# The first attention's ternary pieces only ahead of eight-matmul products, and pair weights requested two pairs ahead

## The chip, the cores and the metric

The kernel runs on all 8 cores of one Trainium2 chip, one launch, each core on its own one of eight sequences of 2048 tokens; the cores don't talk to each other. The metric is the device time in microseconds of the slowest core.

## The reference: what is computed

Two layers of a pre-norm transformer, each an attention and a feed-forward network, on x of 8 x 2048 x 1024. Cut to what matters here:

```python
x = x + attn0(layernorm(x))   # softmax attention, 16 heads of 64, Wqkv 3072x1024, Wo
x = x + ffn0(layernorm(x))    # gelu, W1 4096x1024 and W2 1024x4096, both made ternary
x = x + attn1(layernorm(x))   # second-order Taylor features, causal
x = x + ffn1(layernorm(x))    # gated, silu, int weights / 127

def _ternary(w):
    scale = max(mean(abs(w)), 1e-8)
    return clip(round(w / scale), -1, 1)
```

## The kernel before

A start block normalises x, projects keys and queries of the first pair of heads and the values of the first eight heads, and bounds the scores of the first pair. Then one long block runs the five engines' programs: first attention (`attn_pe`, `attn_act`, `attn_dve`, `attn_pool`, `attn_sp`), its output projection, ffn0, second attention, ffn1.

**The first attention** goes over 8 pairs of heads and, in each, 4 chunks of 512 queries: 32 blocks, block b = 4 * pair + chunk. A block has 16 steps (one tile of 128 keys each). In a step TensorE makes the scores of the step after next (two matmuls into S, L692), then the values of this one (two matmuls into G[b % 2], L709); ScalarE makes the exponential between (L797), with a bound NEGC per pair instead of a running maximum. The other half of G is free in the block, and TensorE uses it for **fills**: pieces of the next pair's preparation, handed out step by step (`fill`). The list FILL says which fills a block has; j counts them in a block:

- K and Q: one product of eight matmuls each (L729), a 512-token chunk of the next pair's keys or queries, with weights in WKP and WQP. K0, K1, K2 stand in a pair's first block; K3, Q0, Q1 in the second; Q2, Q3 in the third.
- V: one product of eight matmuls (L738), the values of 128 tokens for the later heads, in pairs 0 to 3: one in the third block, three in the fourth.
- NK and NQ: one matmul each, sums of squares of keys or queries; NK in the third block, NQ in the fourth.
- GB: the last fill of a pair, one matmul that spreads the bound to all partitions (L752); it comes behind three empty turns. ScalarE needs its read-out for the next pair's NEGC (L801 to L805).
- T (blocks 7 and 23): the mean of the absolute weights of W1 or W2. B (block 28): the bias through the output weights.

A fill's result stands in G until VectorE reads it out (`take_fill`: L263 for K, L260 for Q, L872 for V, L875 and L877 for NK and NQ maxima, L881 for GB) and counts f_ev. TensorE waits before fill j until fill j - 2 is read out (two halves), and before the first values of a block until all fills of the block before are, since they lie in the accumulator that these values take. In the third block without V the order of fills is NK0, Q2, NK1, Q3, NK2, NK3, with V it is NK0, Q2, NK1, Q3, NK2, V, NK3; in the fourth with V it is NQ0, V, NQ1, V, NQ2, NQ3, V, GB (block 7: T, V, NQ0, V, NQ1, NQ2, V, NQ3, GB), without V NQ0 to NQ3 and GB.

**VectorE** runs an order written out by hand: at the start of a block it takes out the accumulator of the block before (L840), normalises the one three blocks back (L850, L851), then alternates fills and **ternary pieces** (`ternary`). W1 and W2 come in 32 slabs of 128 x 1024 each, twice: first a sum of absolute values (one piece per slab, L815), then after T a comparison in two pieces per slab (L828 into TMP, L831 into WTB, which GpSimd stores as bf16 for ffn0). PIECES says how many pieces a block has (2 to 8); they are spread evenly over the gaps between its fills.

**GpSimd** (`attn_pool`) issues the transfers: three slab buffers, slab n + 3 when slab n is done; the store of a compared slab; at slab SLABS[4 * pair], which is the first of that pair's blocks, the weights of the next pair (`load_pair`: 256 KB each of keys' and queries' after the cast to bf16), and at pair 4 the output weights WO0 (2 MB after the cast). Ahead of the pair's weights it waits until all fills of the pair before are multiplied, as the buffers WKP and WQP are two each. SyncE's queue carries the denominators, not touched here.

Of the kernel before, what the change touches and what calls it, by code (L numbers as in the profile page):

```python
# [85 lines left out]
def build_program(T=2048):  # L86
# [35 lines left out]
    def sem(name):  # L122
        return st.enter_context(nc.semaphore(name))
# [154 lines left out]
    def load_pair(e, pr):  # L278
        e.dma_start(WKP[pr % 2][:, :], dram["wk0"][pr]).then_inc(d_wqk[pr % 2], 16)
        e.dma_start(WQP[pr % 2][:, :], dram["wq0"][pr]).then_inc(d_wqk[pr % 2], 16)  # L280
# [206 lines left out]
    af_mm = sem("af_mm")  # L487
# [60 lines left out]
    FILL = []  # L548
    nv = 0
    for b in range(NB):  # L550
        pr, qc = divmod(b, NT)
# [17 lines left out]
    PIECES = [(5, 5, 5, 5, 5, 5, 2, 7, 7, 7, 7, 7, 7, 7, 7, 8)[b % 16] for b in range(NB)]  # L569
# [3 lines left out]
        SLABS.append(64 * (b // 16) + min(steps, 32) + max(0, steps - 32) // 2)  # L573
    SIZE = {"K": 8, "Q": 8, "V": 8, "NK": 1, "NQ": 1, "GB": 4, "T": 1, "B": 64}

    def fills_of(pair):

        return FBASE[NT * pair]

    with ExitStack() as ps:  # L580
# [102 lines left out]
        def attn_pe(e):  # L683
# [89 lines left out]
            for b in range(NB):  # L773
                pieces = fill(b) if FILL[b] else iter(())
                total = sum(SIZE[k] for k, _ in FILL[b])
                done = 0
                for kt in range(NKT):
                    i = b * NKT + kt
                    if i + 2 < NSTEP:
                        scores(i + 2)  # L780
                    values(i)
                    want = min(total, max(total * (kt - 2) // 12, kt - 2)) if kt < 14 else total
                    while done < want:
                        next(pieces)
                        done += 1
                for _ in pieces:
                    pass
# [21 lines left out]
        def attn_dve(e):  # L809
# [28 lines left out]
            def take_out(b):  # L838
                e.wait_ge(s_pv, (b + 1) * NKT)
                e.tensor_copy(TU[b % 3][:, :], G[b % 2][:, :]).then_inc(po_ev, 1)  # L840
# [52 lines left out]
                    e.drain()  # L893

            for b in range(NB):
                nf = len(FILL[b])
                if b > 0:
                    take_out(b - 1)
                if b > 2:
                    normalize(b - 3)  # L900
                if b > 1:
                    reciprocals(b - 2)
                gaps = max(nf, 1)
                done = 0
                for j in range(gaps):

                    first = nf > 0 and FILL[b][0][0] == "T"
                    if first and j == 0:
                        take_fill(b, 0)
                    while done < PIECES[b] * (j + 1) // gaps:  # L910
                        next(tern, None)
                        done += 1
                    if j < nf and not (first and j == 0):
                        take_fill(b, j)
            for _ in tern:
                pass
# [29 lines left out]
        def attn_pool(e):  # L946
# [9 lines left out]
            for n in range(3):  # L956
                load_slab(n)
            for n in range(128):
                for pr in range(1, 7):
                    if n == SLABS[NT * pr]:  # L960
                        e.wait_ge(af_mm, fills_of(pr))
                        load_pair(e, pr + 1)
                        if pr == 4:
                            e.dma_start(WO0[:, :], dram["wo0"]).then_inc(d_wo0, 16)
                w, r = divmod(n, 64)
                if r < 32:
                    e.wait_ge(t_sum, w * 32 + r + 1)
                else:
                    m = w * 32 + r - 32
                    e.wait_ge(t_cmp, m + 1)  # L970
                    e.dma_start(slab_b(w, m % 32), WTB[m % 3][:, :]).then_inc(d_st[m % 3], 16)
                if n + 3 < 128:
                    load_slab(n + 3)
# [716 lines left out]
```

## Time and profile before

| | us |
|---|---|
| median of 3 runs | 2441.51 (2362.55 to 2622.87) |
| the profiled execution | 2351.34 |
| its span, slowest core | 2349.8 (cores 2327.6 to 2349.8) |
| first attention on that core | 113.9 to 784.7 |

One execution is profiled, on the slowest of its cores. An engine's instruction is busy time; "idle before it" is how long the engine stood still, with what released it. A row of a table of stretches has: stretch, length, busy us (instructions) of PE, weight loads, DVE, ACT and POOL, the granted clock of TensorE (1.00 is 2.4 GHz, 0.50 is 1.2 GHz), the DMA engines' busy share, GB/s. Matmuls are pipelined: one of 512 columns is shown as about 0.38 us, though they start 0.22 us apart.

### The profile page before, as it was taken

The numbers are of one execution on the slowest core, as the hardware profiler recorded it, in microseconds if no ns is written. First come the engines' busy times: TensorE is split into PE (matmuls) and PEld (weight loads), VectorE is DVE, ScalarE is ACT, GpSimd is POOL, SyncE is SP. The second block draws the span as 40 slices with busy tenths as digits, with TensorE's granted clock in tenths as the row PEclk, the third lists the DMA queues.
The fourth block names the chain that finished last, engine by engine and source line by source line (L and its number), as shares of the span: only waits on it lengthen the run. The fifth ranks groups of instructions, "written<-read, shape, count | busy, mean of one in ns | idle before, by whom it ended". The sixth has DMA issues, their size and how long they took to land.

```text
span 2349.8 us, 29476 instructions; the slowest of 8 cores (2327.6 to 2349.8 us)
## 1 busy us (share of the span) xinstructions
PE 2154.4 (92%) x9812; PEld 816.1 (35%) x9812; DVE 880.1 (37%) x1180; ACT 1113.3 (47%) x1221; POOL 173.6 (7%) x277
## 2 busy tenths in 40 slices
PE   3899899998899789999999996899997999999999
PEld 1322222222222234444444442122222444444444
DVE  3555565745566451111111154454432332111111
ACT  0387787788889424040404023688987131001100
POOL 0111111211112100000000000000000100110000
PEclk8899999999999899999999996599999999999999
DMA  8244355665445656757573502100101655774427
GB/s 98 42 130 145 104 148 142 148 167 158 122 149 168 195 132 170 145 150 146 150 144 99 100 1 46 34 29 24 38 15 36 81 85 83 108 108 72 72 41 112
DMA packets 310639, 242.86 MB, mean 103 GB/s; under 512 B 207456, under 2 KB 272992, under 8 KB 310240
## 3 DMA queue, kind: packets, MB, share of 16 engines
q0 software_dynamic: 111376, 147.87, 31.0%
q1 hardware_dynamic: 199120, 93.12, 16.0%
q8 instruction: 86, 1.41, 0.3%
q14 instruction: 57, 0.47, 0.1%
HBM read 270.83 MB, written 25.69 MB: 126 GB/s over the span
## 4 chain that ended last, share of the span: by engine, by line
PE 77%; DMA 8%; ACT 4%; DVE 3%; issue 2%; DVEq 1%; SPq 0%; POOL 0%; ACTq 0%; POOLq 0%
PE S L1496 14%; PE G L1066 9%; PE S L1054 9%; PE G L709 9%; PE G L1522 7%; PE G L1303 6%; PE S L692 5%; PE G L729 4%; PE S L1281 4%; ACT P L797 2%; PE S L1156 2%; PE G L1262 2%; DMA X<-x 2%; ACT PA L1359 2%; PE S L1022 1%
## 5 line engine op out<-in xcount | busy, mean ns | idle before, releaser
L797 ACT ACTIVATE P<-S,NEGC 128x1024 bf16<-128x1024 f32 x512 | 550.0, 1134 | 105.7 <-PE S L692 103.8
L709 PE MATMUL G<-P,V 128*128 128x512 bf16 x1024 | 323.2, 399 | 18.2 <-DVE NRED L875 17.2
L1359 ACT ACTIVATE PA<-S,CB 128x1024 bf16<-128x1024 f32 (+1 forms) x320 | 296.0, 991 | 77.4 <-PE S L1281 76.4
L692 PE MATMUL S<-QP,KP 64*128 64x512 bf16 x1024 | 206.8, 398 | 27.1 <-ACT P L797 14.6
L1534 ACT ACTIVATE MASK<-S 128x512 bf16<-128x512 f32 x96 | 57.3, 597 | 363.1 <-PE S L1496 363.1
L1054 PE MATMUL S<-XL,W1S 128*128 128x512 bf16 x1024 | 224.0, 381 | 2.6 <-DMA W1S<-w1b 2.6
L1066 PE MATMUL G<-HID,W2S 128*128 128x512 bf16 x1024 | 221.7, 379 | 4.5 <-ACT HID L1078 4.5
L1078 ACT ACTIVATE HID<-S,B 128x512 bf16<-128x512 f32 x128 | 86.9, 686 | 285.9 <-PE S L1054 285.6
L1303 PE MATMUL G<-PA,V 128*128 128x512 bf16 (+3 forms) x640 | 192.5, 387 | 28.3 <-DVE PA L1402 27.7
L1496 PE MATMUL S<-XL,WGS 128*128 128x512 bf16 x768 | 183.1, 382 | 11.1 <-DMA WUS<-wu 11.1
L1496 PE MATMUL S<-XL,WUS 128*128 128x512 bf16 x768 | 182.5, 381 | 0.0
L1522 PE MATMUL G<-HH,WDS 128*128 128x512 bf16 x768 | 166.2, 379 | 4.8 <-DMA WDS<-wd 2.5
L1549 DVE TENSOR_TENSOR HH<-MASK,S 128x512 bf16<-128x512 bf16 x96 | 66.0, 687 | 266.4 <-PE S L1496 262.2
L1054 PEld LDWEIGHTS S<-XL,W1S 128*128 128x128 bf16 x1024 | 100.5, 98 | 124.9 <-issue 5.3
L1066 PEld LDWEIGHTS G<-HID,W2S 128*128 128x128 bf16 x1024 | 99.9, 98 | 126.2 <-issue 6.3
L1281 PE MATMUL S<-Q,K 32*128 32x512 bf16 (+3 forms) x640 | 124.6, 383 | 17.7 <-ACT PA L1359 11.7
L692 PEld LDWEIGHTS S<-QP,KP 64*128 64x128 bf16 x1024 | 53.3, 93 | 248.5 <-issue 248.1
L1090 DVE SCALAR_TENSOR_TENSOR X<-G,B,X 128x512 f32<-128x512 f32 x32 | 24.0, 751 | 299.0 <-PE G L1066 299.0
L1496 PEld LDWEIGHTS S<-XL,WGS 128*128 128x128 bf16 x768 | 75.3, 98 | 102.8 <-issue 13.4
L1522 PEld LDWEIGHTS G<-HH,WDS 128*128 128x128 bf16 x768 | 74.9, 98 | 96.2 <-issue 6.2
L709 PEld LDWEIGHTS G<-P,V 128*128 128x128 bf16 x1024 | 58.9, 98 | 141.2 <-issue 141.2
L1496 PEld LDWEIGHTS S<-XL,WUS 128*128 128x128 bf16 x768 | 75.4, 98 | 91.8 <-issue 2.0
(174 smaller groups left out, 1936.5 us busy)
## 6 DMA issues: line engine op xcount, KB each, us to landing
WSL<-w POOLq DMA_DIRECT2D x128, 512.0 KB, 4.8
W1S<-w1b SPq DMA_DIRECT2D x32, 1024.0 KB, 6.9
W2S<-w2b SPq DMA_DIRECT2D x32, 1024.0 KB, 8.3
WGS<-wg POOLq DMA_DIRECT2D x12, 1024.0 KB, 10.1
WUS<-wu POOLq DMA_DIRECT2D x12, 1024.0 KB, 14.3
WDS<-wd POOLq DMA_DIRECT2D x16, 768.0 KB, 8.3
RB<-rden SPq DMA_DIRECT2D x64, 128.0 KB, 3.7
w1b<-WTB POOLq DMA_DIRECT2D x32, 256.0 KB, 4.2
```

What stands on the lines that cost most here:

```text
L692: m = e.matmul(S[:, (i % 2) * 1024 + aa * 512: (i % 2) * 1024 + aa * 512 + 512], KP[pr % 2][64 * aa:64 * aa + 64, kt * 128:(kt + 1) * 128] ...
L709: m = e.matmul(G[b % 2][:, aa * 512:(aa + 1) * 512], V0[:, v0:v0 + 128], P[i % 4][:, aa * 512:(aa + 1) * 512], start=(kt == 0), stop=(kt = ...
L729: m = e.matmul(px, WB[:, c * 128:(c + 1) * 128], x0s(c, a * 512, 512), start=(c == 0), stop=(c == NFC - 1))
L797: e.activation(P[i % 4][:, :], S[:, (i % 2) * 1024:(i % 2) * 1024 + 1024], AF.Exp, bias=NEGC[pr % 2][:, 0:1]).then_inc(s_exp, 1)
L1054: m = e.matmul(S[:, (g % 4) * 512:(g % 4) * 512 + 512], W1S[n % 3][:, c * 512 + (i % 4) * 128: c * 512 + (i % 4) * 128 + 128], XL[tc][:, c ...
L1066: m = e.matmul(G[1][:, (n % 2) * 512:(n % 2) * 512 + 512], W2S[n % 3][:, k * 128:(k + 1) * 128], HID[:, k * 512:(k + 1) * 512], start=(k = ...
L1078: e.activation(HID[:, i * 512:(i + 1) * 512], S[:, (g % 4) * 512:(g % 4) * 512 + 512], AF.Gelu, bias=B1[:, i:i + 1]).then_inc(f_gel, 1)
L1281: m = e.matmul(S[:, (i % 2) * 1024 + aa * 512 + off: (i % 2) * 1024 + aa * 512 + 512], K1[r:r + 32, t * T + kt * 128: t * T + kt * 128 + 128],
L1303: m = e.matmul(G[b % 2][:, aa * 512 + off:(aa + 1) * 512], v1_weights(kt, p, aa), P1[i % 4][:, aa * 512 + off:(aa + 1) * 512], start=(kt = ...
L1359: e.activation(P1[i % 4].rearrange("p (a f) -> p a f", a=2)[:, :, off:512], S[:, (i % 2) * 1024:(i % 2) * 1024 + 1024].rearrange("p (a f) ...
L1496: m = e.matmul(S[:, bank * 512:(bank + 1) * 512], W[n % 2][:, c * 512 + f0: c * 512 + f0 + 128], XL[2 * tch + col][:, c * 512:(c + 1) * 51 ...
L1522: m = e.matmul(G[1][:, (n % 2) * 512:(n % 2) * 512 + 512], WDS[(n // 2) % 2][:, k * 128:(k + 1) * 128], HH[k][:, (q % 2) * 512:(q % 2) * 5 ...
```

## The change

Three things, all in the first attention. A function `pieces_before(b)` puts a block's pieces, by shares, ahead of the fills that are products of eight matmuls (K, Q, V; share 3, a V far behind the first NQ share 1). In fourth blocks without V they go ahead of the first NQ (3), NQ3 (1) and GB (3). Other fills get none, and the pieces of a block stay as many as they were; T's special case goes. Second, TensorE gives out a block's turns by `total * (kt - 2) // 12` alone, without the floor of `kt - 2`, which matters where a block has fewer than 12 turns (fourth blocks without V: 8, or 9 with T). Third, GpSimd requests the weights of pair + 2 where it requested those of pair + 1, from pair 0 on (there without a wait, behind the first three slabs) and up to pair 5.

```diff
--- before.py
+++ after.py
@@ -573,6 +573,24 @@
         SLABS.append(64 * (b // 16) + min(steps, 32) + max(0, steps - 32) // 2)
     SIZE = {"K": 8, "Q": 8, "V": 8, "NK": 1, "NQ": 1, "GB": 4, "T": 1, "B": 64}
 
+    def pieces_before(b):
+
+
+        kinds = [k for k, _ in FILL[b]] or ["B"]
+        has_v = "V" in kinds
+        share = []
+        for j, k in enumerate(kinds):
+            if k in ("K", "Q", "V"):
+                share.append(1 if "NQ" in kinds and j > kinds.index("NQ") + 4 else 3)
+            elif k == "NQ" and not has_v:
+                share.append({0: 3, 3: 1}.get(FILL[b][j][1], 0))
+            elif k == "GB" and not has_v:
+                share.append(3)
+            else:
+                share.append(1 if k == "B" else 0)
+        upto = [PIECES[b] * sum(share[:j + 1]) // sum(share) for j in range(len(share))]
+        return [n - m for n, m in zip(upto, [0] + upto)]
+
     def fills_of(pair):
 
         return FBASE[NT * pair]
@@ -779,7 +797,7 @@
                     if i + 2 < NSTEP:
                         scores(i + 2)
                     values(i)
-                    want = min(total, max(total * (kt - 2) // 12, kt - 2)) if kt < 14 else total
+                    want = min(total, max(0, total * (kt - 2) // 12))
                     while done < want:
                         next(pieces)
                         done += 1
@@ -893,24 +911,16 @@
                     e.drain()
 
             for b in range(NB):
-                nf = len(FILL[b])
                 if b > 0:
                     take_out(b - 1)
                 if b > 2:
                     normalize(b - 3)
                 if b > 1:
                     reciprocals(b - 2)
-                gaps = max(nf, 1)
-                done = 0
-                for j in range(gaps):
-
-                    first = nf > 0 and FILL[b][0][0] == "T"
-                    if first and j == 0:
-                        take_fill(b, 0)
-                    while done < PIECES[b] * (j + 1) // gaps:
+                for j, count in enumerate(pieces_before(b)):
+                    for _ in range(count):
                         next(tern, None)
-                        done += 1
-                    if j < nf and not (first and j == 0):
+                    if j < len(FILL[b]):
                         take_fill(b, j)
             for _ in tern:
                 pass
@@ -956,10 +966,11 @@
             for n in range(3):
                 load_slab(n)
             for n in range(128):
-                for pr in range(1, 7):
+                for pr in range(6):
                     if n == SLABS[NT * pr]:
-                        e.wait_ge(af_mm, fills_of(pr))
-                        load_pair(e, pr + 1)
+                        if pr > 0:
+                            e.wait_ge(af_mm, fills_of(pr))
+                        load_pair(e, pr + 2)
                         if pr == 4:
                             e.dma_start(WO0[:, :], dram["wo0"]).then_inc(d_wo0, 16)
                 w, r = divmod(n, 64)
```

## Rows read from the trace of the kernel before

**Rows 1.** Stretches: all eight pairs, blocks 5, 16, 27; columns as explained above.

```profile
sum 670.80, PE 613.91 PEld 180.32 DVE 394.92 ACT 553.89 POOL 110.49; mean PE 76.74 PEld 22.54 DVE 49.37 ACT 69.24 POOL 13.81
...
221.50:240.90 19.40, 19.23 (x90) 5.83 (x89) 11.91 (x13) 17.40 (x17) 2.12 (x4) 1.00 0.47 146
...
468.70:494.00 25.30, 21.72 (x82) 5.63 (x83) 7.81 (x10) 17.65 (x17) 3.45 (x7) 0.80 0.94 197
...
694.50:720.30 25.80, 18.49 (x78) 4.78 (x76) 18.96 (x27) 17.30 (x19) 5.62 (x10) 0.93 0.51 164
```

**Rows 2.** The waits, 113 to 785 us: who waited for whom, us, times, longest.

```profile
PE G L709 <- DVE NRED L875: 17.2, 7, 4.9
...
DVE RACC L815 <- DMA WSL<-w: 15.2, 7, 7.1
PE S L692 <- ACT P L797: 14.6, 10, 3.0
...
PE G L729 <- DMA WQP<-wq: 5.8, 5, 2.3
...
PE G L738 <- DVE NRED L877: 3.8, 3, 1.8
...
PE S L692 <- DVE NRED L877: 3.2, 3, 1.8
PE G L752 <- DVEq L276: 1.8, 1, 1.8
```

**Rows 3.** Stretches at the lower clock, eleven in all: the first, and the sum.

```profile
202.90:206.30 3.40, 3.40 (x12) 0.59 (x10) 1.19 (x2) 3.00 (x4) 0.53 (x1) 0.50 1.08 226
...
sum 48.00, PE 44.52 PEld 8.82 DVE 26.55 ACT 31.62 POOL 7.30; mean PE 4.05 PEld 0.80 DVE 2.41 ACT 2.87 POOL 0.66
```

**Rows 4.** TensorE's timeline: start, length, operation, idle time before it, releaser.

```profile
202.20 0.39 PE L692 MATMUL S<-QP,KP 64*128 64x512 bf16 x2 [2.47 <-ACT P L797]
...
265.04 0.38 PE L709 MATMUL G<-P,V 128*128 128x512 bf16 x1 [1.83 <-DVE NRED L875]
...
355.46 0.38 PE L709 MATMUL G<-P,V 128*128 128x512 bf16 x1 [1.80 <-DVE NRED L875]
...
701.55 0.59 PE L709 MATMUL G<-P,V 128*128 128x512 bf16 x1 [4.89 <-DVE NRED L875]
```

**Rows 5.** VectorE's timeline, end of block 26.

```profile
694.94 1.22 DVE L870 TENSOR_TENSOR QS<-QP 128x2048 bf16<-128x2048 bf16 x1
696.26 1.29 DVE L831 SCALAR_TENSOR_TENSOR WTB<-WSL,THRV,TMP 128x1024 bf16<-128x1024 f32 x1
697.73 0.69 DVE L875 TENSOR_REDUCE NRED<-G 128x1 f32<-128x512 f32 x1 [0.19 <-issue]
698.34 0.83 DVE L828 TENSOR_SCALAR TMP<-WSL,THRV 128x1024 bf16<-128x1024 f32 x1
...
700.71 0.69 DVE L875 TENSOR_REDUCE NRED<-G 128x1 f32<-128x512 f32 x1 [0.19 <-issue]
```

**Rows 6.** VectorE's timeline, end of block 10.

```profile
347.74 1.23 DVE L870 TENSOR_TENSOR QS<-QP 128x2048 bf16<-128x2048 bf16 x1
...
352.37 0.69 DVE L872 CAST V<-G 128x512 bf16<-128x512 f32 x1 [0.40 <-PE G L738]
...
354.62 0.69 DVE L875 TENSOR_REDUCE NRED<-G 128x1 f32<-128x512 f32 x1 [0.19 <-issue]
```

**Rows 7.** VectorE's timeline, end of block 3.

```profile
198.00 0.69 DVE L872 CAST V<-G 128x512 bf16<-128x512 f32 x1 [2.00 <-PE G L738]
...
199.74 0.15 DVE L881 TENSOR_REDUCE NRED<-G 128x1 f32<-128x2 f32 x1
```

**Rows 8.** GpSimd's timeline at block 16: the output weights' issue.

```profile
469.99 0.57 POOL L964 DMA_DIRECT2D WO<-wo  x1
```

**Rows 9.** The chain that ended last, block 16: start, us, what.

```profile
472.79 20.14 DMA WSL<-w
```

**Rows 10.** The page's DMA issues: KB each, median us from issue to landing.

```profile
WSL<-w POOLq DMA_DIRECT2D x128, 512.0 KB, 4.8
```

## The prediction, before the change was run

> **What bounds the kernel now.** The change touches the first attention alone, which on the slowest core runs from 113.9 to 784.7 us. I first cut that stretch into its eight pairs and 32 blocks (pair, query chunk; block 4p+q), by the starts of the first exponentials, and read the busy time of each engine: TensorE is busy 613.9 of 670.8 us, 92% [rows 1], so a saving counts only where it stands still or runs at its lower clock. Block 5 is an undisturbed one: 90 matmuls started in 19.40 us, TensorE busy 19.23, at the full clock of 2.4 GHz [rows 1]; that is 0.22 us per matmul, and ScalarE's 17.4 us of exponentials fit under it. Block 16 starts fewer and takes 25.3 us; block 27 starts 78 and takes 25.8, where ScalarE's 17.3 would set the pace [rows 1]. The seven fourth blocks of a pair with a successor are all stretched like block 27, and blocks 4, 8, 12, 20 and 24 a little; second and third blocks run at 0.22 us per matmul.
>
> Then I read for what TensorE waits [rows 2]. Four causes carry nearly everything: value products of a new block wait for the read-out of the last NK fill (17.2 us, 7 times, once per pair); scores wait for the exponentials behind the new softmax bound (14.6, 10 times); products and scores wait for the NQ read-outs (3.8 and 3.2) and the bound's matmul once for the bound (1.8); the first K product waits for the pair's weights (5.8, 5 times). Last, the clock: within the 670.8 us I find eleven stretches, 48.0 us together, at 1.2 GHz, of which the first stands for the rest [rows 3]. Each follows a stop of TensorE, such as those of 2.47, 1.80 and 4.89 us in [rows 4]; the stop of 1.83 at 265.04 there was followed by none, nor were stops much shorter than these.
>
> **Term A, pieces between fills in third blocks.** In block 26 VectorE reads out Q3, squares it, then does a ternary piece, NK2's maximum, two pieces, NK3's maximum [rows 5]. The change puts behind Q3 none of the six pieces that stood there in blocks 18, 22 and 26. NK2's maximum then starts when the square ends, at 696.16, and NK3's ends 2 x 0.69 later, at 697.55 instead of 701.40: 3.85 us off a stop of 4.89 [rows 4], so 1.04 stays. Blocks 18 and 22 have the same order and keep the same 1.04. In blocks 10 and 14 a V product stands between NK2 and NK3, and seven pieces are put as 2, 2 and 3, the three ahead of V being second half, first half, second half. Behind the square (ends 348.97) come NK2's maximum 0.69, then 1.28 + 0.83 + 1.28 and some 0.5 of drains, so V is read out at 353.5 instead of 352.37 and NK3's maximum ends at 354.9 instead of 355.31 [rows 6]: 1.4 of 1.80 stays, twice. In blocks 2 and 6 two and one pieces end before V's product does: 0.2 stays, twice. Left over 3 x 1.04 + 2 x 1.4 + 2 x 0.2 = 6.3; gain 17.2 - 6.3 = 10.9. If the bunched pieces hide wholly, 3.1 is left and the gain is 14.1.
>
> **Term B, inside fourth blocks with V.** A piece between V's read-out and NQ2's maximum goes; the waits of 3.8 are three of this kind [rows 2]. But in blocks 11 and 15 three pieces ahead of V take about 4 us, some 0.7 longer than V's product lasts. I take 2.0 (0 to 3.8).
>
> **Term C, the softmax bound.** In block 3, V's read-out ends at 198.69, a ternary piece follows, and GB's maximum is at 199.74 [rows 7]. Now it follows V at once: 0.9 earlier. The chain behind it (ScalarE's bound, one exponential, then the scores at 202.20, a stop of 2.47 [rows 4]) keeps about 1.6. Block 7 loses the piece ahead of NQ3 too, which is most of the 1.8 for which the bound's matmul waits: 2.1. Block 11: 0.5. Together 3.5; block 15 is in F.
>
> **Term D, fourth blocks without V (19, 23, 27).** The NQ waits of 3.2 go, as those maxima now stand without pieces between. Against this the eight fills are spread to step 14, where GB came at step 10, and three pieces stand just ahead of GB. In block 23 seven pieces at about 2.5 us for two, four maxima of 0.69 and the bound's 0.9 make 12.5 us from T's read-out at step 4, against some 11 steps of 1.02 (17.3 / 17 [rows 1]): GB's maximum comes about 2.0 late, in the others 0.25. That is 3.2 - 2.5 = 0.7 (from -2.5, where it hides nothing, to 3.2).
>
> **Term E, weights requested two pairs ahead.** They are issued at the same places of GpSimd's queue, behind the same wait for the previous pair's fills, as many bytes each time; only the pair they belong to is another. A new load stands behind the first three slabs, at the attention's start; slab 3 is needed some 10 us later and covers it. The load at block 24 and its wait fall away. The wait of 5.8 goes, since a load that lands 6 to 9 us after its issue now has some 80 us; of it 2.3 lie in block 16 and are counted in F. Gain 3.5.
>
> **Term F, block 16, where the output weights are loaded.** They are issued at 469.99, behind the pair's, and the slab requested next, at 472.79, lands 20.14 us later [rows 8, 9], where a slab's median is 4.8 [rows 10]. K2's read-out there comes after the two pieces that need it, and block 17's values wait for K2. The change moves none of this: K2's order (1, 2, 2 pieces) is the same. So the weights' wait and the low clock of block 16 are not won; TensorE will stop later, for some 5 us, before block 17. What comes is the shift of the issue: the piece of 1.28 (with 0.2 of drain) that stood ahead of GB, and some 1.0 of GpSimd's store and slab issues now done before GB's matmul: 2.5 (0 to 2.5). The Trainium skill, "DMA: Bandwidth & Descriptors", section "Issuing engines are not separate DMA queues", says that transfers started by any of the engines interleave on the same 16 DMA engines. By that the slab would share them with the output weights and land some 5 us sooner, and the sum below would end near 2318; the row, in which the small transfer came in behind the large one, decides, and nothing is taken from the page.
>
> **Term G, the clock.** Of 48.0 us at half clock 10.3 lie in block 16. Of the other 37.7, 24.1 lie where TensorE sets the pace (each us costs half: 12.0) and 13.6 in blocks 19, 23, 27, where ScalarE has slack (I take a quarter, 3.4): 15.4 to be had. The stops that are left, 1.0 to 1.6 us, lie between those that the trace shows without a fall and those with one; I take half, 7.7, and subtract 2.5 for the new stop before block 17: 5.2 (from -2.5 to 15.4).
>
> **Sum.** 10.9 + 2.0 + 3.5 + 0.7 + 3.5 + 2.5 + 5.2 = 28.3 us. The profiled execution took 2351.3 us (span 2349.8), so 2323. It stands 90 under the median of the runs shown and 11 under the lowest of them; the later stages are not touched. With every low bound (A and C and E as taken, B 0, D -2.5, F 0, G -2.5) the gain is 12.9: 2338. With every high one it is 14.1 + 3.8 + 3.5 + 3.2 + 3.5 + 2.5 + 15.4 = 46.0: 2305.
>
> **Rivals.** *Only moved* (2 in 10): the pieces wait elsewhere. V's read-out, late behind its bunch, takes the place of NK3's and NQ2's; the clock stays as it is, because stops of 1.4 to 1.6 us still bring it down. Then A gives 7, B and G nothing, D -2.5: 7 + 3.5 + 3.5 - 2.5 = 11.5 at most, and if C's stop is paid by V as well, 4: 2340 to 2347. For it: the bunches of three compare pieces, 4 us, are as long as the product that is to hide them. Against: VectorE is busy only 11.9 of block 5's 19.4 us [rows 1], and its idle time lies ahead of the read-outs of products, where the pieces now go.
>
> *Slower* (1 in 10): bunches outrun the slabs. There are three slab buffers, and a slab is back some 6 us after its last use (4.8 of transfer, the rest GpSimd's issue). Today VectorE's sums wait 7 times for a slab, 15.2 us, 2.2 each [rows 2]. The change makes 28 bunches of two or more pieces. If each comes out over 1.0 us late on TensorE's path, the 28.3 is eaten; at 2.2 each the time is 2351.3 + 28 x 2.2 - 28.3 = 2385. Against: a bunch of three halves needs two slabs at most, and in blocks 10, 11, 26 and 27 I find each slab's last use more than 6 us before its buffer is needed again.
>
> *More* (5 in 100): block 16 is not held by the slab, or the clock stays up throughout: 2304 or less.
>
> **Chances.** The forecast's own case, 2305 to 2338, has 65 in 100, the three rivals 20, 10 and 5. The range, 2306 to 2352, takes in the forecast and the first rival whole and leaves out the others, some 16 in 100. A difference of 2% (47 us) is about what a measurement of this kernel can tell from no change. Faster than that needs all of the high bounds or the third rival and has 6 in 100; slower than that needs (47 + 28.3) / 28 = 2.7 us on the path at each bunch, a part of the second rival, 3 in 100; within 2%, 91.
>
> **What would show it.** Attention near 643 us instead of 670.8. Values waiting for NK3's maximum: 6 us instead of 17.2, with 1.4 left at blocks 10 and 14. No wait of a K product for weights. Block 16 still at 24 us or more, with the stop moved to block 17's first values. If VectorE's waits for slabs rise well over today's 15.2, or V's read-out is named where NK3's was, the step on the bunches is wrong; if low-clock stretches stay at 48 us though the stops shrink, G is.

## The result, and the profile after

The changed kernel takes 2326.04 us (median of four executions, 2322.67 to 2326.77). The kernel before, run beside it once more, has a median of 2402.03 over its four executions (2361.76 to 2622.87); two of the four were disturbed, and ratios here and below leave such executions out. So taken the ratio is 0.9844, with a 95% interval of 0.9821 to 0.9868: the kernel is 1.56% faster, within the 2% band. The profiled execution went from 2351.34 to 2322.67 us, 28.7 less; the forecast was 28.3 less, and 2323.

A length is used from here on that is sharper than the total: the first attention on each core, from the start of its first exponential to the end of its last, and its mean over the eight cores of the profiled execution. Before it was 668.2 us (664.8 to 671.3 over the cores), after it is 639.6 (635.9 to 643.0). The span outside it is untouched by the change and differs by up to 18 us from core to core (1663.4 to 1681.6 after).

The stretches of the slowest core (core 5), as in [rows 1]: all eight pairs, then blocks 5, 16, 17, 24 and 27. The columns are us, then busy time and instructions of TensorE, its weight load, VectorE, ScalarE and GpSimd, then TensorE's granted clock, the share of the DMA engines and GB/s.

```profile
114.00:753.50 639.50, 601.39 (x2756) 179.69 (x2756) 394.72 (x497) 552.29 (x534) 109.48 (x204) 0.98 0.53 153
216.60:236.00 19.40, 19.23 (x90) 5.83 (x89) 11.90 (x13) 17.41 (x17) 2.11 (x4) 1.00 0.50 150
450.80:469.80 19.00, 17.52 (x81) 5.41 (x82) 7.32 (x9) 17.25 (x16) 2.40 (x5) 1.00 0.97 171
469.80:495.10 25.30, 21.52 (x89) 5.91 (x88) 14.16 (x15) 17.61 (x16) 3.20 (x7) 0.87 0.56 186
610.50:631.80 21.30, 20.04 (x82) 5.57 (x83) 10.53 (x13) 17.66 (x17) 3.56 (x6) 0.84 0.44 125
669.60:689.10 19.50, 17.09 (x78) 4.72 (x76) 16.37 (x25) 17.05 (x20) 3.93 (x8) 1.00 0.56 173
```

Against [rows 1] the attention of the slowest core (core 3 before, core 5 after) is 31.3 us shorter (670.8 to 639.5); the rest of the span took 2.6 more. Of the 31.3, 18.8 are time in which TensorE stood still (56.9 to 38.1), and 12.5 are its busy time (613.9 to 601.4), though it did the same 2756 matmuls. That goes with the clock: its busy time in the stretches at 1.2 GHz fell from 44.5 us [rows 3] to 18.6 (the four rows below), and half of the difference is 12.9. Block 5, which had nothing to gain, is the same to the hundredth. Block 27 fell from 25.8 to 19.5. Block 16 fell from 25.3 to 19.0, and block 17, which took 19.4 us before, now takes 25.3: what one won the other lost. In block 24 the clock is 0.84. The row of block 17 before:

```profile
494.00:513.40 19.40, 19.05 (x90) 5.72 (x89) 13.27 (x15) 17.33 (x17) 3.17 (x6) 1.00 0.55 167
```

The waits of the attention, as in [rows 2]: who waited for whom, us, times, longest.

```profile
DVE RACC L833 <- DMA WSL<-w: 18.0, 6, 8.5
PE S L710 <- ACT P L815: 16.3, 10, 2.7
...
DVE TMP L846 <- DMA WSL<-w: 7.9, 5, 2.5
...
PE G L727 <- DVE NRED L893: 5.1, 5, 1.3
...
PE G L727 <- DVE KP L263: 3.8, 1, 3.8
...
PE G L764 <- DVE V L890: 1.3, 2, 0.7
...
PE G L764 <- DVE NRED L895: 1.0, 1, 1.0
...
PE G L756 <- DVE NRED L895: 0.6, 1, 0.6
```

The line of L727 on L893 is that of 17.2 us in [rows 2]. The products' wait for weights is gone. The scores' wait for the exponentials, which in seven places is the stop behind a new softmax bound, has not shrunk: 14.6 before, 16.3 now. And a new line stands at 3.8 us: values that wait for a K read-out, once.

TensorE's timeline at those places: a new block's values behind NK3 (block 10), the stops behind the bound ahead of blocks 4, 8 and 24, and the stop ahead of block 17. In brackets are the idle time before the instruction and what ended it.

```profile
344.68 0.59 PE L727 MATMUL G<-P,V 128*128 128x512 bf16 x2 [1.28 <-DVE NRED L893]
198.87 0.39 PE L710 MATMUL S<-QP,KP 64*128 64x512 bf16 x2 [1.73 <-ACT P L815]
282.89 0.39 PE L710 MATMUL S<-QP,KP 64*128 64x512 bf16 x2 [1.73 <-ACT P L815]
611.76 0.61 PE L710 MATMUL S<-QP,KP 64*128 64x512 bf16 x2 [2.69 <-ACT P L815]
475.60 1.01 PE L727 MATMUL G<-P,V 128*128 128x512 bf16 x2 [3.78 <-DVE KP L263]
```

The stretches at 1.2 GHz on that core, as in [rows 3]. There are four left, 20.4 us together, where eleven made 48.0.

```profile
283.40:286.80 3.40, 3.40 (x10) 0.48 (x8) 2.76 (x4) 2.94 (x4) 0.54 (x2) 0.50 0.64 116
368.70:372.10 3.40, 3.40 (x10) 0.62 (x9) 1.96 (x2) 2.89 (x4) 1.08 (x2) 0.50 0.49 116
474.50:481.30 6.80, 5.70 (x15) 1.15 (x16) 4.69 (x7) 3.21 (x3) 1.58 (x3) 0.50 0.58 192
611.10:617.90 6.80, 6.14 (x17) 1.28 (x18) 3.29 (x5) 5.62 (x6) 1.42 (x2) 0.50 0.55 134
```

The two of 3.4 us follow stops of 1.73 behind the bound; the two of 6.8 begin within the stops of 3.78 and 2.69. The mean over the cores fell from 55.0 to 27.7 us; this mean, used as "low clock" below, takes in a stretch of some 5 to 7 us at the start of the attention, which the eleven and the four leave out.

Two places of the engines behind these stops. First the chain of waits at block 16 (start, us, what), and VectorE at its end:

```profile
455.36 16.86 DMA WSL<-w
```

```profile
472.31 2.49 DVE L833 TENSOR_REDUCE RACC<-WSL 128x1 f32<-128x1024 f32 x2 [5.97 <-DMA WSL<-w]
474.71 0.74 DVE L263 TENSOR_SCALAR KP<-G,BK 128x512 bf16<-128x512 f32 x1
```

This answers to [rows 9]: the slab requested behind the output weights still takes 16.9 us (20.1 before); the sums wait for it, and K2's read-out, which block 17's values need, stands behind the sums. Then VectorE's timeline ahead of block 24:

```profile
606.25 0.75 DVE L846 TENSOR_SCALAR TMP<-WSL,THRV 128x1024 bf16<-128x1024 f32 x1 [0.26 <-issue]
607.08 1.28 DVE L849 SCALAR_TENSOR_TENSOR WTB<-WSL,THRV,TMP 128x1024 bf16<-128x1024 f32 x1
608.62 0.76 DVE L846 TENSOR_SCALAR TMP<-WSL,THRV 128x1024 bf16<-128x1024 f32 x1 [0.26 <-issue]
609.29 0.15 DVE L899 TENSOR_REDUCE NRED<-G 128x1 f32<-128x2 f32 x1
```

The bound's matmul started at 607.94 and ended 0.28 later, and its maximum on VectorE comes at 609.29, behind a piece that was under way. So the three pieces that the change puts just ahead of GB there are worth about 1 us of the stop of 2.69, as long as GB is multiplied this late; where no piece stands in the way the stop is 1.73.

### The profile page after: what moved, and what is told of

Its sections match the earlier page's. It is cut to its first block, busy times and chain, and to the rows that moved or that the text cites. A ratio compares the mean times of both kernels' runs of the same rounds, so it can differ in the third digit from the quotient of the medians.

```text
span 2321.1 us, 29475 instructions; the slowest of 8 cores (2300.7 to 2321.1 us)
## 1 busy us (share of the span) xinstructions
PE 2151.6 (93%) x9812; PEld 815.7 (35%) x9812; DVE 880.0 (38%) x1180; ACT 1113.3 (48%) x1221; POOL 174.2 (8%) x277
## 4 chain that ended last, share of the span: by engine, by line
PE 78%; DMA 6%; ACT 5%; issue 3%; DVE 2%; DVEq 1%; SPq 0%; ACTq 0%; POOLq 0%
PE S L1507 14%; PE G L1077 10%; PE G L727 9%; PE S L1065 9%; PE G L1533 6%; PE G L1314 6%; PE S L710 6%; PE G L747 4%; PE S L1292 4%; ACT P L815 3%; PE G L1273 2%; PE S L1167 2%; ACT PA L1370 2%; DMA X<-x 2%; PE S L1033 1%
## 5 line engine op out<-in xcount | busy, mean ns | idle before, releaser
L727 PE MATMUL G<-P,V 128*128 128x512 bf16 x1024 | 316.4, 391 | 9.7 <-DVE NRED L893 5.1
L710 PE MATMUL S<-QP,KP 64*128 64x512 bf16 x1024 | 203.3, 391 | 26.7 <-ACT P L815 16.3
L1314 PE MATMUL G<-PA,V 128*128 128x512 bf16 (+3 forms) x640 | 198.2, 397 | 27.5 <-DVE PA L1413 26.7
L727 PEld LDWEIGHTS G<-P,V 128*128 128x128 bf16 x1024 | 58.6, 98 | 129.3 <-issue 129.3
## 6 DMA issues: line engine op xcount, KB each, us to landing
WUS<-wu POOLq DMA_DIRECT2D x12, 1024.0 KB, 13.2
```

Source lines behind the costliest of these rows:

```text
L710: m = e.matmul(S[:, (i % 2) * 1024 + aa * 512: (i % 2) * 1024 + aa * 512 + 512], KP[pr % 2][64 * aa:64 * aa + 64, kt * 128:(kt + 1) * 128] ...
L727: m = e.matmul(G[b % 2][:, aa * 512:(aa + 1) * 512], V0[:, v0:v0 + 128], P[i % 4][:, aa * 512:(aa + 1) * 512], start=(kt == 0), stop=(kt = ...
L1314: m = e.matmul(G[b % 2][:, aa * 512 + off:(aa + 1) * 512], v1_weights(kt, p, aa), P1[i % 4][:, aa * 512 + off:(aa + 1) * 512], start=(kt = ...
```

## The experiments

Ten kernels were run. Each stands against the kernel before or the changed one; its ratio is to runs of the kernel before on the same chip. "Attention" is the mean length defined above.

**The two parts by themselves.** The first kernel has the new order of pieces, with the old requests for weights and the old pace of matmuls:

```diff
-                    want = min(total, max(0, total * (kt - 2) // 12))
+                    want = min(total, max(total * (kt - 2) // 12, kt - 2)) if kt < 14 else total
...
-                for pr in range(6):
+                for pr in range(1, 7):
...
-                        if pr > 0:
-                            e.wait_ge(af_mm, fills_of(pr))
-                        load_pair(e, pr + 2)
+                        e.wait_ge(af_mm, fills_of(pr))
+                        load_pair(e, pr + 1)
```

> The changed order of pieces alone; turns are given out as before the change and weights are requested one pair ahead as before. First attention took 668.2 us before and 639.6 after as a mean over the cores (670.8 and 639.5 on the slowest). Theory (terms A to D and most of G are the pieces' doing, E the loads'): the weights' waits of K products come back, 5.8 us in five places, of which 2.3 in block 16 are free; attention 642 to 646, values waiting for NK3's maximum 5 us as after. Rival (the pieces only move, the loads brought the gain): attention 655 or more, and V's read-out named where NK3's was.

Measured: attention 637.1, 5 us under the range expected, low clock 18.0 us; 2320.44 us, ratio 0.9831 (0.9759 to 0.9903). The second is the kernel before with the early requests alone:

```diff
-                for pr in range(1, 7):
+                for pr in range(6):
...
-                        e.wait_ge(af_mm, fills_of(pr))
-                        load_pair(e, pr + 1)
+                        if pr > 0:
+                            e.wait_ge(af_mm, fills_of(pr))
+                        load_pair(e, pr + 2)
```

> The kernel before with the weights requested two pairs ahead and nothing else. Theory: 3.5 us of waits go, and one or two of the eleven low-clock stretches that follow the weights' waits: attention 661 to 665 as a mean over the cores; block 16 shorter and block 17 longer by the same, since the output weights still hold the slab. Rival (loads brought the gain): 645 or less. Third possibility (the wait was hidden by the bound's chain in front of it): 667 or more.

Measured: attention 666.8, low clock 54.9; 2353.24 us, ratio 0.9979 (0.9949 to 1.0009). The whole gain comes with the order of the pieces; the early requests, alone, bring 1.4 us of attention (less than the 3 us and more expected, and nearly the third possibility) and no change in time that could be told from none. Three things say why. TensorE's timeline with the pieces alone shows the only two waits for weights that are left on its slowest core, where that of the kernel before had five:

```profile
460.61 1.01 PE L747 MATMUL G<-XLN,WKP 128*128 128x512 bf16 x2 [2.62 <-DMA WQP<-wq]
540.83 0.59 PE L747 MATMUL G<-XLN,WKP 128*128 128x512 bf16 x2 [1.93 <-DMA WQP<-wq]
```

Over the eight cores the picture is another: the waits for weights come to 3.1 us per core before and 2.8 with the pieces alone. They all but go at blocks 4, 8 and 12 (1.1 to 0.2 together), stay at block 16 (1.6 to 1.4) and grow at 20 and 24 (0.4 to 1.3). The 5.8 us of [rows 2] were the largest of the eight cores. GpSimd's timeline ahead of block 4 shows what became of the first ones:

```profile
194.95 0.53 POOL L964 DMA_DIRECT2D WSL<-w  x1 [4.39 <-DVE RACC L833]
197.83 0.53 POOL L279 DMA_DIRECT2D WKP<-wk  x1 [2.35 <-PE G L770]
198.34 0.55 POOL L280 DMA_DIRECT2D WQP<-wq  x1
```

Here the request leaves 0.55 us after the bound's matmul ended (197.28), released by it. In the kernel before it left at 200.89, 2.0 us after that matmul (198.87), behind a slab that GpSimd had first to ask for. A piece that VectorE no longer does ahead of GB is a slab that GpSimd need not fetch ahead of the weights. Last, the waits of the loads alone, attention of the slowest core, show where the wait of [rows 2] went when only the weights came early:

```profile
PE G L709 <- DVE NRED L875: 17.1, 7, 4.8
PE S L692 <- ACT P L797: 14.6, 8, 3.0
PE G L709 <- DVE KP L263: 4.6, 1, 4.6
```

NK3 and the bound stand as they did (17.2 and 14.6), no weights are waited for, and 4.6 us for a K read-out are new, at block 17: with the weights there, TensorE only reaches the output weights' slab sooner.

**The pace of the matmuls.** The changed kernel, with the pace of the kernel before:

```diff
-                    want = min(total, max(0, total * (kt - 2) // 12))
+                    want = min(total, max(total * (kt - 2) // 12, kt - 2)) if kt < 14 else total
```

> The changed kernel with the old floor on the turns, so that in blocks 19, 23 and 27 GB is multiplied at step 10 again instead of 14. Theory (term D: GB's maximum comes late because of the slower turns and the three pieces ahead of it): the stops of 1.73, 2.69 and 2.25 us ahead of blocks 20, 24 and 28 fall to some 1.0 and the low clock at block 24 goes: attention 634 to 637. Rival (the slower turns are what keeps TensorE from waiting for the NQ maxima): stops of 1 us and more inside blocks 19, 23 and 27 come back as before the change, attention 640 to 644.

Measured: attention 637.8, 1.8 less than with the new pace, and 0.8 over the 634 to 637 expected. On its slowest core, with the three pieces still ahead of GB, the stops ahead of blocks 20, 24 and 28 go back to 1.00, 0.99 and 1.27, and block 24 loses its low clock (21.2 to 19.0 us, median over the cores). But inside block 23 the NQ read-outs are waited for again, as the rival had it: 1.89 us at 600.35, followed by a low clock from 600.6 on, and 1.17 in block 27. Both were partly right: the new pace moves a stop from inside the fourth block to its end, and costs 1.8 us on balance, less than the cores of one execution differ among themselves (633.7 to 639.8). There is no ratio for this kernel; its lowest time was 2323.19. This run also shows what the early requests bring on top of the new order, as it differs from the first kernel by them alone: 637.8 against 637.1, nothing. Over the eight cores the waits for weights go from 2.8 us to none, and the values' wait for a K read-out rises from 1.2 to 3.7.

**The output weights.** The changed kernel, with the output weights' 2 MB load cut in eight and put behind eight slabs:

```diff
...
-                        if pr == 4:
-                            e.dma_start(WO0[:, :], dram["wo0"]).then_inc(d_wo0, 16)
...
+                c = n - SLABS[NT * 4]
+                if 0 <= c < 8:
+                    e.dma_start(WO0[:, c * 1024:(c + 1) * 1024],
+                                dram["wo0"][:, c * 1024:(c + 1) * 1024]).then_inc(d_wo0, 16)
```

> The changed kernel with the output weights requested in eight parts, one behind each of eight slab requests from block 16 on, instead of 2 MB at once. Theory (term F: the slab behind the output weights lands 17 us after its request and holds K2's read-out): the stop of 3.78 us ahead of block 17 and the low clock behind it go, block 17 falls from 25.3 to 19.4: attention 633 to 634.5. Rival (the transfers' total, not their order, is too much for these blocks): the stop spreads over blocks 17 and 18, 637 or more.

Measured: attention 634.7, 0.2 over its range; 2320.84 us, ratio 0.9831 (0.9743 to 0.9919). VectorE's timeline at the same place as above, and block 17 in stretches:

```profile
464.69 1.22 DVE L833 TENSOR_REDUCE RACC<-WSL 128x1 f32<-128x1024 f32 x1 [2.05 <-DMA WSL<-w]
465.94 0.75 DVE L263 TENSOR_SCALAR KP<-G,BK 128x512 bf16<-128x512 f32 x1
```

```profile
465.00:484.30 19.30, 19.13 (x89) 5.78 (x88) 12.45 (x14) 17.26 (x16) 4.75 (x9) 1.00 0.89 212
```

The sums wait 2.05 instead of 5.97 us for a slab, the stop ahead of block 17 is gone with the low clock behind it, and the block is back at 19.3. So the one long load was the cause of the 6 us that moved from block 16 to 17.

**The bound earlier.** The changed kernel with the old pace, the last V product of a fourth block put behind GB, the pieces that stood ahead of GB put behind it, and ScalarE's three instructions for the negated bound begun two key tiles earlier:

```diff
-            for place_v in ((), (), (5,), (1, 3, 6))[qc]:
+            for place_v in ((), (), (5,), (1, 3, 9))[qc]:
...
-                share.append(3)
+                share.append(0)
...
+        if "GB" in kinds and not has_v:
+            share.append(3)
...
-                if qc == NT - 1 and kt == NKT - 1 and pr < 7:
+                if qc == NT - 1 and kt == NKT - 3 and pr < 7:
...
```

> The changed kernel with the softmax bound made early: in fourth blocks with V the last V product stands behind GB instead of ahead of it; in those without V the old pace of turns, and the three pieces behind GB's read-out; ScalarE does the three small steps to the new NEGC behind its 14th, 15th and 16th exponential of the pair's last block instead of all behind the 16th. Theory (term C: what is left ahead of each new pair is the chain GB, its maximum, three steps, one exponential): the stops of 1.73 (five), 2.69 and 2.25 us, 13.6 together, shrink below 0.8 each, and with them the low clock behind blocks 7, 11 and 23: attention (639.6 after, mean over the cores) 622 to 630, whole kernel 2310 to 2318. Rival (TensorE would stand there anyway, for the last fill's read-out or the exponential itself): 635 or more, the stop then put down to V's read-out.

Measured: attention 631.3, low clock 13.2; 2326.95 us (lowest 2314.62), ratio 0.9825 (0.9761 to 0.9889). It missed its range by 1.3. The stops ahead of new pairs shrank, as wanted, to 0.37 to 0.93 us ahead of blocks 8, 20, 24 and 28 (13.6 together before, 2.6 now), but the one ahead of block 17 grew by 2.6, as TensorE came to the output weights' slab sooner still:

```profile
473.42 1.01 PE L729 MATMUL G<-P,V 128*128 128x512 bf16 x2 [6.34 <-DVE KP L263]
```

With the output weights in eight parts besides (the diff of the fourth kernel on top of this one):

> The run with the early bound, and the output weights in eight parts. If the two act in different places they add: 5.5 us less than the run with the early bound alone, attention 617 to 625, whole kernel 2304 to 2313. If not, the new pair's start after block 19 or 23 waits for slabs or for the pair's weights.

Measured: attention 624.2, low clock 8.7; 2318.43 us (lowest 2309.3), ratio 0.9796 (0.9756 to 0.9836). The parts bring 7.1 us here, where alone they brought 4.9, since the stop they remove had grown.

**The stop behind the bound, made longer.** One more maximum on VectorE in the bound's chain, its result unused:

```diff
+                    e.reduce_max(NRED[:, 8:9], px, axis=AX.X)
```

> The changed kernel with one more maximum over 512 columns (0.69 us, result unused) on VectorE ahead of GB's, so that the stop ahead of each new pair is 0.69 longer, 2.4 instead of 1.73 in five places. If stops cost their length alone: 7 x 0.69 = 4.8, attention 644 to 645. If the low clock comes with longer stops (term G): after 1.73 us two of five stops on the slowest core were followed by it, after 1.80 to 2.47 nearly all before the change; then two to four more low stretches at about 1.7 us each, attention 647 to 652.

Measured: attention 645.8 (641.5 to 652.2 over the cores), 6.2 longer than the changed kernel's; 2333.53 us, ratio 0.9873 (0.9839 to 0.9907). The seven stops of the slowest core are now 2.33 five times, 3.29 and 2.61: 0.36 to 0.6 longer each. Their added length, 3.9 us on every core (13.6 to 17.5), leaves 2.3 of the 6.2. The low clock rose from 27.7 to 31.8 us in the mean, and on the slowest core from four stretches to seven. TensorE's timeline there, ahead of blocks 4 and 8:

```profile
201.91 0.39 PE L710 MATMUL S<-QP,KP 64*128 64x512 bf16 x2 [2.33 <-ACT P L815]
286.53 0.61 PE L710 MATMUL S<-QP,KP 64*128 64x512 bf16 x2 [2.33 <-ACT P L815]
```

Two stops of one length: behind the first the scores run at 0.39 us for two, the full clock, behind the second at 0.61. The result lies between length alone (644 to 645) and the theory with the clock (647 to 652). TensorE's busy time grew by 3.6 us in the mean for the same matmuls, so the clock is part of the price of a stop; this run doesn't settle how large a part.

**The slabs.** The rival on the slower side, made as strong as it gets: all pieces of a block in one bunch, ahead of its first product.

```diff
+        if any(k in ("K", "Q", "V") for k in kinds):
+            first = next(j for j, k in enumerate(kinds) if k in ("K", "Q", "V"))
+            share = [1 if j == first else 0 for j in range(len(kinds))]
```

> The changed kernel with all pieces of a block ahead of its first eight-matmul product (blocks without such a product unchanged). This is the rival on the slabs, pushed: five sums need five slabs at once, seven comparing halves three and a half, with three buffers and some 6 us to bring one back. Theory: the read-out of that product comes late by the time of the pieces that don't fit under it (five sums and two slabs' return, 6 to 10 us, in most of the blocks 0 to 22): attention 680 or more, VectorE's waits for slabs above 60 us. Rival (pieces may stand anywhere as long as none stands ahead of a single matmul): 645 or less.

Measured: attention 721.2, low clock 102.1; 2401.04 us, ratio 1.0158 (1.0118 to 1.0199). The waits of its attention, slowest core:

```profile
DVE RACC L836 <- DMA WSL<-w: 63.7, 18, 12.6
...
DVE TMP L849 <- DMA WSL<-w: 43.0, 15, 6.6
```

So bunches can outrun three slab buffers, and it costs more than the whole gain. With the shares that the change has, the sums' wait for slabs is 18.0, 2.8 above [rows 2], and that of the comparing pieces fell from 11.7 (by a further line of that view) to 7.9: the mechanism is real, and the change stays short of it.

**Better shares.** On the sixth kernel, the pieces of third and fourth blocks dealt out anew, with fewer of them ahead of the read-outs that the traces still name:

```diff
-                share.append(1 if "NQ" in kinds and j > kinds.index("NQ") + 4 else 3)
+                share.append(2 if k == "V" and "V" in kinds[:j] or k == "V" and "NK" in kinds else 3)
...
-                share.append({0: 3, 3: 1}.get(FILL[b][j][1], 0))
+                share.append({0: 1 if "T" in kinds else 2, 3: 2 if "T" in kinds else 1}.get(FILL[b][j][1], 0))
...
-            share.append(3)
+            share.append(4)
```

> The run with the early bound and the output weights in parts, with other shares: in blocks 10 and 14 pieces 2, 3, 2 instead of 2, 2, 3, in fourth blocks with V 3, 2, 2 (block 3: 2, 1, 2) instead of 3, 3, 1, and in blocks 19, 23 and 27 fewer ahead of the first NQ and more behind GB. Theory (terms A, B and D: what is left are read-outs late behind bunches of three comparing halves, 1.28 at blocks 11 and 15, 0.64 inside them, 1.89 in block 23, 1.17 in block 27): these stops go or halve, attention 617 to 621 instead of 624.2. Rival (the lateness is the maxima's and squares' own work, not the bunch): within 1 us of 624.2.

Measured: attention 617.8 (617.3 to 618.6 over the cores), low clock 5.8; 2309.11 us (2301.49 to 2311.78), ratio 0.9788 (0.9755 to 0.982). Its attention as a stretch, and two lines of its waits, slowest core:

```profile
113.20:730.90 617.70, 594.20 (x2756) 179.27 (x2756) 394.86 (x497) 550.69 (x533) 112.93 (x211) 1.00 0.58 158
```

```profile
PE S L712 <- ACT P L817: 6.8, 12, 2.2
PE G L729 <- DVE NRED L897: 2.6, 3, 0.9
```

The clock is at 2.4 GHz but for some 5 us at the start, TensorE is busy 96% of the time, and what is left of the two largest waits is 9.4 of the 31.8 us of [rows 2]. This is the shortest attention of the study; by the timed ratio it can't be told from the sixth kernel.

**The early requests again, where they are not masked.** The sixth kernel with the requests of the kernel before:

```diff
-                for pr in range(6):
+                for pr in range(1, 7):
...
-                        if pr > 0:
-                            e.wait_ge(af_mm, fills_of(pr))
-                        load_pair(e, pr + 2)
+                        e.wait_ge(af_mm, fills_of(pr))
+                        load_pair(e, pr + 1)
```

> The run with the early bound and the output weights in parts, with the weights requested one pair ahead again. In the run of the pieces alone the weights' wait was down to two places, since the pieces' order let GpSimd ask sooner and the bound's stop covered the rest. Theory (the early request is worth what nothing else covers): without the bound's stop and without the output weights in front K0's product waits for its weights again at most pairs, 1 to 3 us each, with low clock behind some: attention 632 to 642 instead of 624.2. Rival (the early request is worth nothing once the pieces are right): 626 or less.

Measured: attention 645.6, 21.4 longer than the sixth's; 2334.93 us, ratio 0.9903 (0.9875 to 0.9931). The first K product of a pair waits for weights at all six pairs, 12.5 us, and the low clock rises from 8.7 to 25.1:

```profile
PE G L749 <- DMA WQP<-wq: 12.5, 6, 2.9
```

The effect is larger than the 8 to 18 us that I had expected. GpSimd's timeline ahead of block 4 shows a reason that I had not thought of:

```profile
198.34 0.53 POOL L279 DMA_DIRECT2D WKP<-wk  x1 [2.07 <-PE G L758]
```

The request is now released by the V product (L758), which this order has put behind GB. It leaves 1.4 us after block 4 began (196.95), where in the kernel before it left as the block began (200.89 against 200.94). And TensorE, without the stop behind the bound, wants the weights 5.5 us into the block (205.37 less a wait of 2.90) instead of 6.2 (207.55 less 0.37). So of the 2.5 us that this wait is longer, 1.4 come from the later request and 0.7 from the earlier need. The early request is worth nothing in the kernel before (ratio 0.9979) and 21 us in an order that asks later and arrives sooner.

## Why the prediction was right or wrong

**The change in time was right, the figure for it badly placed.** I forecast 28.3 us off the profiled execution, and its successor shows 28.7. But I gave the time as 2323 on the profiled execution, which I knew to stand 90 us under the median shown, and left it at that. Read against the medians measured, 2402 or 2441, 2323 is 3.3 or 4.9% less, two to three times the 1.56% that the kernel won. The step that failed is the baseline in the sum: the 28.3 were taken off one execution, with the 90 us to the median left unexplained, and these 90 us were no part of the kernel's time. The kernel before, run again beside the experiments, takes 2348 to 2379 us in 21 of 27 executions. What should stand in such a sum is the change itself, 28 us or 1.2%, and that level, near 2360, on which to set it. On that level 28.3 gives 2332, and the measured 2326 is 6 below: the ratio of 0.9844 is about 37 us of 2360, somewhat more than the 28.7 of the profiled pair, as the profiled execution of before was faster than all four of its timed ones. The attention, all that the change touches, lost 28.6 us in the mean of the cores; where the rest of the 37 lies was not traced. By the timed runs the gain was sized a little low too, 1.2% against at least 1.32%. That 28.3 and 28.7 agree to 0.4 us is luck: the attention of the slowest core fell by 31.3, the rest of the span took 2.6 back, and in the sum F was too high and G too low, as shown below.

**Term A, NK3.** Right. 17.2 fell to 5.1, a gain of 12.1 where I had 10.9. At blocks 10 and 14 1.28 is left (forecast 1.4), at 18, 22 and 26 0.85 (1.04), at 2 and 6 nothing (0.2).

**Term B, inside fourth blocks.** Right. The V product's waits for NQ went from 3.8 to 0.6; V's own read-out, late behind its bunch, took back 1.3 (two stops of 0.65, in blocks 11 and 15), 0.3 of which there was before. 2.2 against 2.0. This is the first rival's mechanism, present at a tenth of the size that it needed.

**Term C, the bound.** Right in mechanism, somewhat large. Behind blocks 3, 7 and 11 the stops of 2.47, 1.29 and 2.01 and the bound's matmul's 1.84 became 1.73 three times: 7.6 - 5.2 = 2.4, against 3.5.

**Term D, fourth blocks without V.** The sign of both halves was right; nothing was left of the 0.7. The NQ waits of blocks 19, 23 and 27 fell from 4.6 (scores 3.2 [rows 2], NQ's own matmuls 1.4 by a further line of that view) to 1.0; the stops ahead of blocks 20, 24 and 28 rose from 0.99, 0.99 and 1.27 to 1.73, 2.69 and 2.25, 3.4 in all. The bound came 0.7 to 1.7 us late in all three, not 2.0 in one and 0.25 in the others. And the stop of 2.69 brought a low clock that block 24 had not had; the third kernel shows that the new pace, which I had priced only as late GB maxima, trades one for the other.

**Term E, the early weights.** This term of the sum was mis-sized: 3.5 taken; measured, 1.4 us of attention alone with a ratio whose interval holds 1, and on top of the new order nothing that stands out of the scatter (637.1 to 637.8). The 5.8 were read on one core; the mean over the eight is 3.1, of which 1.6 lie in block 16. The waits did go, as I said. But each was one link of a chain: TensorE arrives sooner and stands at the next thing that is late, in block 17 at once. By parts, the order of the pieces alone takes the attention from 668.2 to 637.1, by 31, more than the 24.8 of the terms A to D, F and G; the early requests then add 0.7 and the new pace 1.8, which gives the 639.6.

**Term F, block 16.** Right as a mechanism, sized too high: 2.5 taken, 0.4 measured. Block 16's gain came back as a stop ahead of block 17, of 3.8 instead of 5 us; blocks 16 and 17 together take 44.3 us where they took 44.7 (25.3 of it in block 16 [rows 1]). The slab did land 2.8 us sooner, counted from the start of block 16 (21.4 against 24.2 us), but the stops of the two blocks together stayed what they were (5.7 before, 5.5 after). One line of "what would show it" was wrong by itself: block 16 at 24 us or more can't be, once its stop has moved to block 17; it takes 19.0. The rule of the Trainium skill that I had weighed ("DMA: Bandwidth & Descriptors", section "Issuing engines are not separate DMA queues") says that transfers interleave, whichever engine started them. By it I had estimated that the slab would land some 5 us sooner; the trace shows 16.86 us for the 512 KB slab behind the 2 MB load, so the row was the better guide. Here GpSimd requested both on one queue, so the trace tests the rule only for transfers of one engine, not of several. The load in eight parts, where sums wait 2.05 us, agrees that it was the one long transfer ahead.

**Term G, the clock.** Right in sign, sized too low: 5.2 taken, about 10 by the prediction's own rule. Outside blocks 16 and 17 the low clock of the slowest core fell from 37.7 to 13.6 us. By that rule the 13.6 still cost half, 6.8, so 15.4 - 6.8 = 8.6 came back. In blocks 16 and 17 together it fell as well, from 10.3 to 6.8 us, 1.7 by the rule, where I had subtracted 2.5 for a new stop without crediting the stretches that end in block 16. TensorE's busy time, which no rule enters, fell by 12.5 us on this core; in blocks 19, 23 and 27, where ScalarE sets the pace, part of that is no gain in time. The rule itself was not measured. The seventh kernel shows only that longer stops bring more low clock.

**The rivals.** *Only moved* did not come: 5.1 us of the NK3 stops are left, not 10, and the low clock halved. *Slower* did not come either, but it was no straw man: with one bunch per block the kernel is 1.6% slower, at 2401 where I had 2385. *More* needed block 16 free of its slab or the clock up throughout; with both, in the ninth kernel, the profiled attention is 50 us shorter than before, and the time 2309, still above the 2304 of that rival.

## What to carry to other kernels

When the times shown scatter as these do, forecast a change, not a time, and say which level it is set on. Read a wait on all cores before it is priced: the 5.8 us of the slowest core were 3.1 in the mean. Take a wait out of a trace's list at its full length only if nothing behind it on the same path is late: the early request was worth nothing in one order of the work and 21 us in another. Work that can go anywhere goes ahead of the longest product that hides it, in portions that the buffers behind it can refill.

## What the runs showed of the hardware

Stops of TensorE that ended alike were not followed alike. In the changed kernel's slowest core five stops were 1.73 us; behind two (282.89 and 367.26) the clock fell to 1.2 GHz for 3.4 us, behind three it stayed. Of the five of 2.33 in the seventh kernel four were followed by a fall. A stop of 2.25 ahead of block 28 was not followed by one, and that of 1.89 in the third kernel's block 23 was. The length of the stop alone does not decide, and what else does was not tried.

A 512 KB slab requested behind a 2 MB load on the same queue landed 16.9 us after its request (20.1 in the kernel before), where the median of all slabs is 4.9 us in the page after. This held with the early requests alone too (20.4), and went with the long load cut in parts, where no slab took more than 8.3 us.
